# Gated cross-attention with a sparse expert layer on one core: expert selection on logits in other steps, first normalisation on ScalarE

## The chip, the core and the metric

The kernel runs on one core of a Trainium2 chip. Its five engines work side by side and meet through semaphores: TensorE (PE), VectorE (DVE), ScalarE (ACT), GpSimd (POOL) and SyncE (SP, which here only issues transfers). The metric is the device time of one execution in microseconds, the median of the runs shown.

## The reference

There are 2048 tokens of 256 numbers (two batches of 1024). The block computes

```
x = x + tanh(g_xattn) * attention(layernorm(x), context, mask)     # 16 heads of 16, 77 keys
x = x + tanh(g_ffn)   * experts(layernorm(x))

experts(x): logits = x @ gate_w                # 8 experts
            p = softmax(logits); top 2 of p; weights p1/(p1+p2), p2/(p1+p2)
            out = sum over the two: weight * gelu(x @ w1[e]) @ w2[e]   # 256 -> 1024 -> 256
```

`layernorm` subtracts the mean and divides by the root of the variance plus 1e-5, with no gain. The weight of the first expert is 1/(1 + exp(l2 - l1)) in terms of the two largest logits, that of the second exp(l2 - l1) times it.

## The kernel before, in words

The tokens are 16 tiles of 128. The **attention stage** is one software pipeline of 24 steps, written out in full; `step(s, u, grp)` is called on every engine for s = 0 to 23 with u = s modulo 4 (`attention_steps`, L312). There is no planner: an engine executes its instructions in the order in which its own `step` issues them, and waits on semaphores. In step s there are at work: tile s (first normalisation, transposition, query projection), tile s-1 (scores, at the end of TensorE's step), tile s-2 (softmax), tile s-3 (transposed probabilities, values, residual, second statistics), tile s-4 (second normalisation, into `rows`) and tile s-5 (its transposition and the gate logits). Each step also prepares two of the 32 slices of the expert weights, which are split into a high and a low half-precision part.

What a step does on each engine, with the lines that matter here, in order:

- VectorE: `normalise` of tile s (L1062; in steps with u=2 it was done at the end of the step before); at u=3 of a group `give_slots` (L1036 to L1055); at u=1 `shift_logits` (L950, L952); score maximum and shift of tile s-2 (L1107, L1114); low part of the transposed tile s (L1121); the rows of tile s-4 (L1133), which wait for `rstd2`; reciprocal, attention output, residual and second statistics of tile s-3 (L1139 to L1156); the logit copy of tile s-5 (L1160); the low part of a weight slice if u is not 1 (L1164); low part of the queries (L1174); at u=1 `select_experts` (L973 to L1016).
- ScalarE: copies out of the transposed probabilities of tile s-3 (L577, L579), the second normalised tile (L598), the high part of the transposed tile s (L607); the high parts of two weight slices (L585), which wait until GpSimd and VectorE have finished the slices before; at u=1 the Exp of the routing (L620); the Exp of the softmax (L624); the high part of the queries (L632); the scaling of one weight slice, or two at u=1 (L639).
- GpSimd: scatters if due (below); the low part of the weight slice that ScalarE has scaled (L513), four pieces, or eight at u=1; then `rstd2` of tile s-3 (L525, L527).
- TensorE: at u=2 the matmuls that count each expert's tokens (L808, L811), between the query projection (L798) and the scores (L825, L831).

Every four tiles form a **group**. Its routing chooses two experts per token, counts, gives each token a row in its expert's region of `token_rows` in main memory and **scatters** its row there twice: `scatter(k, g)` (L482) issues two indirect transfers from GpSimd's queue for tile k of group g, L485. So a group has eight of them. Before, scatters 0 and 1 are issued at u=3 and scatters 2 and 3 at the following u=0 (the last group: all four at u=3, in step 23). The groups' selections fall in steps 9, 13, 17 and 21.

After step 23 VectorE works out which expert each block of 128 rows belongs to, SP pads the regions, waits for all scatters, and loads the first blocks. The **expert stage** (L838 on) then runs 39 blocks through TensorE, two at a time first.

In the prologue GpSimd computes `rstd1`, the inverse deviation of four tiles at a time (`inverse_deviation`, L450), the first four tiles before step 0 and the others at the end of its step 1.

```python
if grp is not None and u == 3:                 # GpSimd, before
    pool.wait_ge(xn2_ready, (grp + 1) * GT)
    pool.wait_ge(slots_ready, grp + 1)
    ...
    scatter(0, grp)
    scatter(1, grp)
...
if u == 0 and s >= 3 * GT:
    pool.wait_ge(xn2_ready, min(s - GT, NT))
    scatter(2, s // GT - 3)
    scatter(3, s // GT - 3)
```

## Time and profile before

| what | value |
|---|---|
| median of 3 runs | 461.39 us (459.45 to 462.69) |
| the profiled execution | 465.59 us, span in the trace 463.7 us |
| mean granted TensorE clock | 0.844 of full |
| TensorE busy | 368.3 us (79% of the span) |
| VectorE busy | 271.8 us (59%) |
| ScalarE busy | 191.5 us (41%) |
| GpSimd busy | 177.6 us (38%) |
| attention stage, with the last scatter | 0 to about 219 us |
| expert stage | about 222 us to the end |

Busy shares are means over two stages with different limits. Times in the trace are counted from the start of the span. An engine is "idle before" an instruction from the end of the one before it; the arrow names what ended that. "xN" joins N like instructions in a row into one line. The slices of the profile's page show VectorE at seven to nine tenths or more from 23 to 175 us and TensorE at nine tenths or more from 232 us on; TensorE stands at nought or a tenth in two slices around 203 to 220 us.

### The profile page before, as it was taken

Reading aid. Unit: us, or ns where it says so; the run is one execution under the profiler, and the core shown is the slowest. Engines: PE = TensorE matmul, PEld = TensorE weight load, DVE = VectorE, ACT = ScalarE, POOL = GpSimd, SP = SyncE. Lnnn points to the kernel's source line nnn. Section 1 sums busy time; section 2 is a strip of 40 time slices with the busy share of each in tenths; the row PEclk is TensorE's granted clock in tenths of the full one; section 3 lists DMA queues with packets and bytes.
Section 4 is the critical chain, followed back from the end, with each engine's and each line's share of the span. In section 5 each row is a group of like instructions: output and inputs, shape, how many; then the busy total and the mean of one; then the engine's idle time right before and its main releaser. Section 6 shows DMA issues by size and latency. Waiting matters only on the chain.

```text
span 463.7 us, 10378 instructions
## 1 busy us (share of the span) xinstructions
PE 368.3 (79%) x3458; PEld 322.9 (70%) x3458; DVE 271.8 (59%) x692; ACT 191.5 (41%) x348; POOL 177.6 (38%) x258
## 2 busy tenths in 40 slices
PE   0634886988788698810799999999999999999990
PEld 0524775877677577710599998999989998877770
DVE  1279876798997998772355555544444455543320
ACT  1355867685676575200333333333333333132210
POOL 7238325445484576375002223333322222241221
PEclk9965959586686669555599999999999999999996
DMA  5997980000021021134302222223333322231201
GB/s 175 317 376 251 364 283 11 13 13 13 12 84 47 0 72 60 46 118 165 94 26 47 47 47 47 47 49 52 56 55 62 49 36 36 36 59 26 24 13 23
DMA packets 31143, 38.84 MB, mean 84 GB/s; under 512 B 3435, under 2 KB 27960, under 8 KB 31096
## 3 DMA queue, kind: packets, MB, share of 16 engines
q1 hardware_dynamic: 22856, 28.38, 19.3%
q0 software_dynamic: 7248, 9.72, 11.7%
q8 instruction: 32, 0.52, 0.5%
q10 hardware_dynamic: 992, 0.09, 0.2%
q14 instruction: 15, 0.12, 0.1%
HBM read 25.28 MB, written 12.90 MB: 82 GB/s over the span
## 4 chain that ended last, share of the span: by engine, by line
PE 59%; DVE 17%; issue 8%; POOL 5%; DMA 4%; ACT 3%; SPq 1%; POOLq 0%; DVEq 0%; ACTq 0%
PE pS L873 24%; PE pP L892 22%; PE pO L732 4%; POOL W L513 3%; DVE mx L1107 2%; DMA prob<-in_v_b 2%; POOL token_rows L485 2%; DVE prob L1114 2%; PE pT L798 2%; DVE qT L1174 1%; ACT W L585 1%; DVE xn L1062 1%; PE pP L723 1%; PE pO L850 1%; PE pO L787 1%
## 5 line engine op out<-in xcount | busy, mean ns | idle before, releaser
L540 POOL DMA_INDIRECT out<-rows,blk_tok x39 | 60.9, 1563 | 179.6 <-ACT rows L661 150.7
L873 PE MATMUL pS<-probT,W 128*128 128x256 f16 (+1 forms) x1104 | 116.3, 261 | 0.0
L873 PEld LDWEIGHTS pS<-probT,W 128*128 x1104 | 98.7, 99 | 14.8 <-issue 0.7
L892 PE MATMUL pP<-W,hidS 128*128 x936 | 105.9, 273 | 3.4 <-issue 2.9
L892 PEld LDWEIGHTS pP<-W,hidS 128*128 128x128 f16 x936 | 90.8, 98 | 15.0 <-issue 4.3
L1266 DVE CAST hidS<-prob 128x512 f16<-128x512 f32 x78 | 33.6, 431 | 96.7 <-PE pP L892 78.6
L513 POOL TENSOR_TENSOR W<-W 128x256 f16<-128x256 f32 x80 | 54.4, 713 | 71.7 <-ACT W L639 71.6
L652 ACT ACTIVATE prob<-pS 128x512 f32<-128x512 f32 x78 | 46.7, 598 | 60.4 <-PE pS L873 60.4
L1268 DVE TENSOR_TENSOR hidS<-prob,hidS 128x512 f16<-128x512 f32 x78 | 54.0, 693 | 2.7
L661 ACT ACTIVATE rows<-pP,blk_w 128x256 f32<-128x256 f32 x39 | 16.8, 472 | 93.2 <-PE pP L892 93.2
L732 PE MATMUL pO<-vbd,probT 128*128 128x51 f32 (+1 forms) x320 | 50.6, 318 | 0.0
L732 PEld LDWEIGHTS pO<-vbd,probT 128*128 128x128 f32 (+1 forms) x320 | 49.2, 238 | 0.2
L585 ACT ACTIVATE W<-W 128x1024 f16<-128x1024 f32 x32 | 32.0, 1048 | 16.6 <-POOL W L513 16.3
L723 PE MATMUL pP<-ident,prob 128*128 128x128 f32 (+1 forms) x160 | 32.5, 352 | 6.8 <-ACT prob L624 5.8
L485 POOL DMA_INDIRECT token_rows<-rows,sloti x32 | 32.1, 1003 | 10.1 <-issue 10.1
L798 PE MATMUL pT<-xnT,wqs 128*128 128x128 f16 x192 | 19.6, 276 | 19.3 <-DVE xnT L1121 19.3
L723 PEld LDWEIGHTS pP<-ident,prob 128*128 128x128 f32 (+1 forms) x160 | 24.1, 179 | 11.2 <-ACT prob L624 6.5
L798 PEld LDWEIGHTS pT<-xnT,wqs 128*128 128x128 f16 x192 | 17.2, 132 | 20.9 <-DVE xnT L1121 20.8
L1114 DVE TENSOR_TENSOR prob<-pS,mx 128x616 f32<-128x616 f32 x32 | 25.3, 794 | 0.6
L577 ACT ACTIVATE probT<-pP 128x512 f32<-128x512 f32 (+1 forms) x48 | 22.4, 491 | 6.0 <-PE pP L723 5.6
L624 ACT ACTIVATE prob<-prob 128x1232 f32<-128x1232 f32 x16 | 19.6, 1224 | 12.8 <-DVE prob L1114 12.8
L1107 DVE TENSOR_REDUCE mx<-pS 128x16 f32<-128x1232 f32 x16 | 22.9, 1431 | 0.0
(170 smaller groups left out, 379.7 us busy)
## 6 DMA issues: line engine op xcount, KB each, us to landing
W<-in_w SPq DMA_DIRECT2D x16, 1024.0 KB, 5.9
rows<-token_rows SPq DMA_DIRECT2D x39, 132.5 KB, 2.5
X<-in_x SPq DMA_DIRECT2D x4, 512.0 KB, 10.7
out<-X SPq DMA_DIRECT2D x16, 128.0 KB, 1.7
token_rows<-W SPq DMA_DIRECT2D x8, 132.5 KB, 3.0
out<-rows,blk_tok POOLq DMA_INDIRECT x39, 3.9
token_rows<-rows,sloti POOLq DMA_INDIRECT x32, 2.6
prob<-in_wkT SPq DMA_DIRECT2D x1, 256.0 KB
```

The costliest lines, as they stand in the source:

```text
L485: pool.indirect_dma_start(out=xs[:, :], out_offset=bass.IndirectOffsetOnAxis(ap=sloti[:, g % 2, c, k:k + 1], axis=0), in_=rows[:, g % 2 * ...
L513: ins = pool.tensor_tensor(W[:, s * 2 + c, 1, n:n + PIECE], Wf[:, s * 2 + c + 2, n:n + PIECE], W[:, s * 2 + c, 0, n:n + PIECE], ALU.subtract)
L540: pool.indirect_dma_start(out=out[:, :], out_offset=bass.IndirectOffsetOnAxis(ap=blk_tok[:, n:n + 1], axis=0), in_=yb[:, i % 2, h, :], in_ ...
L585: act.activation(W[:, at(s * 2 + c), 0, :].rearrange("p o f -> p (o f)"), Wf[:, at(s * 2 + c + 2), :].rearrange("p o f -> p (o f)"), ACT.C ...
L652: act.activation(hid[:, n % NS, :], hbank[n % NS][:, 0:512], ACT.Gelu_apprx_tanh, scale=1.0 / WSCALE).then_inc(h_act, 1)
L723: mm = pe.transpose(pP[0:n, r % 2, (c - 4 * r) * P:(c - 4 * r + 1) * P], prob[:, ap, c * P:c * P + n], ident[:, :])
L732: mm = pe.matmul(pO[:, head0[c] * VW:(head0[c] + CH) * VW], probT[0:n, c * P:(c + 1) * P], vbd[0:n, at(b), c, :].rearrange("p o n -> p (o ...
L798: mm = pe.matmul(pQ[:, g * P:(g + 1) * P], wqs[:, ws, k, g * P:(g + 1) * P], xnT[:, a, xp, k, :], start=(n == 0), stop=(n == 3 * KD - 1))
L873: mm = pe.matmul(hbank[s % NS][:, m * w:(m + 1) * w], We[:, at(e), k, ws, f * P:(f + 1) * P].rearrange("p o n -> p (o n)"), xT[:, xp, k, : ...
L892: mm = pe.matmul(ybank[i % 2][:, h * D:(h + 1) * D], hidS[:, s % NS, hp, m * w + h * P:m * w + (h + 1) * P], We[:, at(e), 2 + f // (KF // ...
L1114: dve.tensor_tensor(shifted[:, r0:r0 + 2, :, :], scores[:, r0:r0 + 2, :, :], peak[:, r0:r0 + 2, :].rearrange("p r (h o) -> p r h o", o=1). ...
L1268: dve.tensor_tensor(hidS[:, n, 1, :], hid[:, n, :], hidS[:, n, 0, :], ALU.subtract).then_inc(h_lo, 1)
```

## The change

Four things are edited.

1. *The first normalisation* of a tile becomes one ScalarE activation, scale `rstd1`, bias `shift1` = -mean * rstd1. Tile 0 is done before step 0, tile s+1 in step s between the queries' high part (L632) and the scaling of the weight slice (L639). GpSimd makes `shift1` in `inverse_deviation`, with two more operations for each four tiles. VectorE's `normalise` goes.
2. *The selection* compares logits, not probabilities: the chosen logit is pushed down by 1e30 before the second maximum. The shift, the sum, its reciprocal and the product with it go; the difference `gap` of the two maxima comes, and ScalarE's Exp is taken of it (128x4, not 128x32). It runs at the end of VectorE's step with u=0 (steps 8, 12, 16, 20); the shares of the two experts are worked out in `share_out` at the end of u=1.
3. *The slots* are given at u=2 instead of u=3, TensorE's counting matmuls come at u=1 instead of u=2.
4. *The scatters* 0 and 1 of a group are issued at u=2; scatter 2 at u=3 ahead of L513, scatter 3 at u=3 behind L513 and ahead of `rstd2`. This holds for the last group too.

```diff
@@ attention_steps
-                step(s, s % UNROLL, s // UNROLL - 2 if s > 2 * UNROLL and s % UNROLL > 0 else None)
+                step(s, s % UNROLL, s // UNROLL - 2 if s >= 2 * UNROLL else None)
@@ GpSimd, inverse_deviation
                 pool.tensor_tensor(rstd1[:, q], ve1[:, q], neghalf[:, q], ALU.pow).then_inc(rstd1_done, 1)
+                pool.tensor_scalar(nmean1[:, q], mv1[:, q, 0], -1.0, None, ALU.mult).then_inc(nmean1_done, 1)
+                pool.wait_ge(rstd1_done, c + 1)
+                pool.wait_ge(nmean1_done, c + 1)
+                pool.tensor_tensor(shift1[:, q], nmean1[:, q], rstd1[:, q], ALU.mult).then_inc(shift1_done, 1)
@@ GpSimd, step
-                if grp is not None and u == 3:
-                    pool.wait_ge(xn2_ready, (grp + 1) * GT)
+                if grp is not None and u == 2:
+                    pool.wait_ge(xn2_ready, min(s - GT, NT))
                     pool.wait_ge(slots_ready, grp + 1)
                     pool.wait_ge(row_meta, grp * 2 + 2)
...
                     scatter(0, grp)
                     scatter(1, grp)
-                    if grp == NT // GT - 1:
-                        scatter(2, grp)
-                        scatter(3, grp)
-                if u == 0 and s >= 3 * GT:
+                if grp is not None and u == 3:
                     pool.wait_ge(xn2_ready, min(s - GT, NT))
-                    scatter(2, s // GT - 3)
-                    scatter(3, s // GT - 3)
+                    scatter(2, grp)
                 if live(s):
                     pool.wait_ge(w_scaled, s + 1)
...
                         ins.then_inc(w_lo, 1)
+                if grp is not None and u == 3:
+                    pool.wait_ge(xn2_ready, min(s - GT + 1, NT))
+                    scatter(3, grp)
@@ ScalarE
+            def normalise(t):
+                act.wait_ge(shift1_done, 1 if t < NT // 4 else 4)
+                if some(t - 1):
+                    act.wait_ge(xnT_ps, t - 1)
+                act.activation(xn[:, t % 2, :], X[:, t, :], ACT.Identity, scale=rstd1[:, t:t + 1],
+                               bias=shift1[:, t:t + 1]).then_inc(xn_ready, 1)
+            normalise(0)
...
-                    act.wait_ge(route_done, grp * 26 + 2)
-                    act.activation(rt["exp"][:, :, :], rt["shift"][:, :, :], ACT.Exp).then_inc(exp_ready, 1)
+                    act.wait_ge(gap_ready, grp + 1)
+                    act.activation(rv["odds"][:, :], rv["gap"][:, :], ACT.Exp).then_inc(exp_ready, 1)
...
+                if live(s + 1):
+                    normalise(s + 1)
@@ TensorE
-                if grp is not None and u == 2:
+                if grp is not None and u == 1:
                     pe.wait_ge(pick_ready, grp + 1)
@@ VectorE, select_experts (the softmax's operations removed)
+                dve.wait_ge(logit_sb, t0 + GT)
+                done(dve.tensor_reduce(V["m1"][:, :], lg, AX.X, ALU.max))
+                after()
+                done(dve.tensor_tensor(R["eq"][:, :, :], lg, wide(V["m1"][:, :]), ALU.is_equal))
...
+                done(dve.scalar_tensor_tensor(out=R["rest"][:, :, :], in0=oh1, scalar=TAKEN, in1=lg,
                                               op0=ALU.mult, op1=ALU.add))
...
+                dve.tensor_tensor(V["gap"][:, :], V["m2"][:, :], V["m1"][:, :], ALU.subtract).then_inc(gap_ready, 1)
...
                 dve.tensor_tensor(pick16[:, :, :], oh1, oh2, ALU.add).then_inc(pick_ready, 1)
@@ VectorE, new
+            def share_out(g, t0):
+                dve.wait_ge(exp_ready, g + 1)
+                done(dve.tensor_scalar(V["ws"][:, :], V["odds"][:, :], 1.0, None, ALU.add))
+                after()
+                done(dve.reciprocal(V["rws"][:, :], V["ws"][:, :]))
+                after()
+                dve.tensor_scalar(comb[:, 0, :], V["rws"][:, :], gffn[:, 0:1], None, ALU.mult).then_inc(first_share, 1)
+                done(dve.scalar_tensor_tensor(out=comb[:, 1, :], in0=V["odds"][:, :], scalar=gffn[:, 0:1],
+                                              in1=V["rws"][:, :], op0=ALU.mult, op1=ALU.mult))
+                dve.wait_ge(first_share, g + 1)
+                dve.tensor_tensor(R["w1"][:, :, :], oh1, wide(comb[:, 0, :]), ALU.mult).then_inc(share_done, 1)
+                after()
+                dve.tensor_tensor(R["w2"][:, :, :], oh2, wide(comb[:, 1, :]), ALU.mult).then_inc(share_done, 1)
@@ VectorE, step
-                if live(s) and u != 2:
-                    dve.wait_ge(rstd1_done, 1 if isinstance(s, int) and s < NT // 4 else 4)
-                    normalise(s, u % 2)
-                if grp is not None and u == 3:
-                    give_slots(grp, s - (2 * UNROLL + 3))
-                if grp is not None and u == 1:
-                    shift_logits(grp, s - (2 * UNROLL + 1))
+                if grp is not None and u == 2:
+                    give_slots(grp, grp * GT)
...
-                if live(s) and u == 1:
-                    normalise(s + 1, (u + 1) % 2)
...
+                if grp is not None and u == 0:
+                    select_experts(grp, grp * GT)
                 if grp is not None and u == 1:
-                    select_experts(grp, s - (2 * UNROLL + 1))
+                    share_out(grp, grp * GT)
```

## Rows read from the trace of the kernel before

**Rows 1.** Stretches: length, busy of PE, PEld, DVE, ACT, POOL; granted clock, DMA, GB/s

```profile
122.00:164.00 42.00, 33.91 (x329) 30.10 (x328) 37.89 (x94) 28.50 (x51) 25.96 (x38) 0.70 0.12 40
197.00:224.00 27.00, 2.64 (x22) 2.09 (x22) 11.86 (x63) 0.61 (x3) 15.48 (x17) 0.50 0.42 142
```

**Rows 2.** Timeline of VectorE, steps 9 to 14: start, duration, engine, line, operation

```profile
100.57 1.43 DVE L1107 TENSOR_REDUCE mx<-pS 128x16 f32<-128x1232 f32 x1
...
107.67 0.60 DVE L1174 SCALAR_TENSOR_TENSOR qT<-pT,qb,qT 128x128 f16<-128x128 f32 x2
...
109.60 0.64 DVE L984 TENSOR_TENSOR rt_c<-rt_eq,desc 128x32 f32<-128x32 f32 x1
...
115.45 1.43 DVE L1107 TENSOR_REDUCE mx<-pS 128x16 f32<-128x1232 f32 x1
...
117.64 0.41 DVE L1121 TENSOR_TENSOR xnT<-pT,xnT 128x256 f16<-128x256 f32 x1
...
136.61 0.40 DVE L1133 TENSOR_SCALAR rows<-X,mv,rstd 128x256 f32<-128x256 f32 x1
...
140.07 0.60 DVE L1174 SCALAR_TENSOR_TENSOR qT<-pT,qb,qT 128x128 f16<-128x128 f32 x2
...
157.23 1.43 DVE L1107 TENSOR_REDUCE mx<-pS 128x16 f32<-128x1232 f32 x1
```

**Rows 3.** Timeline of GpSimd, steps 9 to 11

```profile
109.52 5.06 POOL L513 TENSOR_TENSOR W<-W 128x256 f16<-128x256 f32 x8 [7.46 <-ACT W L639]
...
114.86 0.57 POOL L527 TENSOR_TENSOR rstd<-ve,neghalf 128x1 f32<-128x1 f32 x1
121.56 3.12 POOL L513 TENSOR_TENSOR W<-W 128x256 f16<-128x256 f32 x4 [6.13 <-ACT W L639]
...
126.41 1.26 POOL L485 DMA_INDIRECT token_rows<-rows,sloti  x1 [0.67 <-issue]
...
130.50 0.96 POOL L485 DMA_INDIRECT token_rows<-rows,sloti  x1 [0.30 <-issue]
```

**Rows 4.** Timeline of ScalarE and GpSimd, steps 3 and 4

```profile
51.61 2.69 POOL L513 TENSOR_TENSOR W<-W 128x256 f16<-128x256 f32 x4 [4.78 <-ACT W L639]
...
54.41 2.00 ACT L585 ACTIVATE W<-W 128x1024 f16<-128x1024 f32 x2 [0.98 <-POOL W L513]
...
57.94 1.05 ACT L639 ACTIVATE W<-W 128x1024 f32<-128x1024 f32 x1
```

**Rows 5.** Groups by line, 0 to 210 us: count, busy us, mean ns, idle before

```profile
L585 ACT ACTIVATE W<-W 128x1024 f16<-128x1024 f32 x32 | 32.0, 1048 | 16.6 <-POOL W L513 16.3
...
L632 ACT ACTIVATE qT<-pT,qb 128x128 f16<-128x128 f32 x32 | 9.8, 358 | 9.2 <-PE pT L798 9.1
...
L1062 DVE TENSOR_SCALAR xn<-X,mv,rstd 128x256 f32<-128x256 f32 x16 | 9.3, 584 | 0.0
```

**Rows 6.** Timeline of VectorE, the last group's routing

```profile
198.40 0.17 DVE L1160 COPY logit<-pO 128x8 f32<-128x8 f32 x1 [2.20 <-PE pO L787]
...
199.97 0.19 DVE L980 TENSOR_REDUCE rv_m<-rt_p 128x4 f32<-128x32 f32 x1
...
202.43 0.18 DVE L1004 TENSOR_TENSOR pick<-chosen 128x32 bf16<-128x32 bf16 x1
...
204.87 0.16 DVE L1055 TENSOR_SCALAR sloti<-slot 128x8 int32<-128x8 f32 x1
```

**Rows 7.** Timeline of VectorE, steps 16 to 19

```profile
177.19 0.45 DVE L1133 TENSOR_SCALAR rows<-X,mv,rstd 128x256 f32<-128x256 f32 x1
...
180.94 1.43 DVE L1107 TENSOR_REDUCE mx<-pS 128x16 f32<-128x1232 f32 x1
...
195.72 0.41 DVE L1133 TENSOR_SCALAR rows<-X,mv,rstd 128x256 f32<-128x256 f32 x1
```

**Rows 8.** Timeline of GpSimd, first and last of the last group's eight scatters

```profile
207.08 0.99 POOL L485 DMA_INDIRECT token_rows<-rows,sloti  x1 [0.16 <-issue]
...
215.97 0.96 POOL L485 DMA_INDIRECT token_rows<-rows,sloti  x1 [0.30 <-issue]
```

More of the change, by code:

```diff
@@ L19 @@
 MASKED = -1.0e30
+TAKEN = -1.0e30
 UNROLL = 4
@@ L174, in flamingo_moe_block @@
         rt = {n: sb("rt_" + n, [P, GT, E], F32) for n in
-              ("shift", "exp", "p", "eq", "c", "p2", "rank", "s1", "s2", "w1", "w2")}
+              ("eq", "c", "rest", "rank", "s1", "s2", "w1", "w2")}
         rv = {n: sb("rv_" + n, [P, GT], F32) for n in
-              ("max", "sum", "rsum", "m1", "f1", "m2", "f2", "ws", "rws")}
+              ("m1", "f1", "m2", "f2", "gap", "odds", "ws", "rws")}
         chosen = sb("chosen", [P, 2, NT, E], BF16)
@@ L279, in flamingo_moe_block @@
         route_done = sem("route_done")
+        gap_ready = sem("gap_ready")
         exp_ready = sem("exp_ready")
@@ L939, in _ @@
             dve.wait_ge(qb_done, 1)
[L941 removed]
+            SELECT = 11
+            SHARE = 14
+            ROUTE = 20
             def wide(v):
                 return v.rearrange("p (t o) -> p t o", o=1).broadcast_to([P, GT, E])
[L946 to L952 removed]
             def select_experts(g, t0):
                 R, V = rt, rv
[L957 to L958 removed]
+                base = g * ROUTE
+                n = 0
                 def done(ins):
@@ L966, in after @@
                     dve.wait_ge(route_done, base + n)
+                lg = logit[:, at(t0, GT), :]
                 dsc = desc[:, :].rearrange("p (o e) -> p o e", o=1).broadcast_to([P, GT, E])
@@ L1004, in select_experts, with done, after @@
                 dve.tensor_tensor(pick16[:, :, :], oh1, oh2, ALU.add).then_inc(pick_ready, 1)
-                done(dve.tensor_tensor(V["ws"][:, :], V["m1"][:, :], V["m2"][:, :], ALU.add))
+                assert n == SELECT, n
+            def share_out(g, t0):
+                R, V = rt, rv
+                base = g * ROUTE
+                n = SELECT
+                def done(ins):
+                    nonlocal n
+                    n += 1
+                    ins.then_inc(route_done, 1)
+                def after():
+                    dve.wait_ge(route_done, base + n)
+                oh1 = chosen[:, 0, at(t0, GT), :]
+                oh2 = chosen[:, 1, at(t0, GT), :]
+                dve.wait_ge(exp_ready, g + 1)
+                done(dve.tensor_scalar(V["ws"][:, :], V["odds"][:, :], 1.0, None, ALU.add))
                 after()
```

50 lines of the change are left out of this document (14 added, 36 removed).

## The prediction, written before the changed kernel was run

> **What bounds the kernel now.** I read the busy shares by stretch first, then the chain of waits, then the timelines of VectorE, GpSimd and ScalarE, step by step. A step works on several tiles at once; u is the step modulo 4, group g is tiles 4g to 4g+3, and "step 12's normalised rows" means the instruction of L1133 issued in step 12. In the middle of the attention stage VectorE is busy 37.9 of 42 us, GpSimd 26.0, ScalarE 28.5; in the 27 us before the expert stage TensorE does 2.6 us of work [rows 1]. The expert stage from 224 us on is TensorE's own and none of its lines is edited, so what the change is worth is how much earlier or later the last scatter to `token_rows` goes out. That scatter starts at 215.97 and is the last of a GpSimd queue [rows 8].
>
> Two things are to be seen ahead of it. First, four steps with one group take 41.78 us: the score maximum L1107 of step 10 starts at 115.45, that of step 14 at 157.23 [rows 2]. In between VectorE spends 7.2 us on one piece (from the end of L1174, 108.27, to 115.45: the normalisation and the selection of group 0), swollen because GpSimd's eight pieces of L513 run at the same time: L984 takes 0.64 us there [rows 2], while in the last group, alone, the operations follow each other at 0.22 us (L980 at 199.97, eleven further steps of the same kind to the pick-up of `pick16` at 202.43; the logit copy before it at 198.40) [rows 6]. Second, in steps 3 to 6 it is not VectorE but a loop of ScalarE and GpSimd: L513 starts at 51.61, releases the next L585 at 54.41, and the scaling L639 that releases the next L513 starts at 57.94 [rows 4], 7.4 us a step.
>
> **The change part by part.**
>
> *The normalisation moves from VectorE to ScalarE.* VectorE loses sixteen L1062 of 584 ns on the mean, 9.3 us in all [rows 5]; one beside L513, as in step 9, takes up to 0.87. ScalarE gains one 128x256 operation with a pointer for scale and one for bias, between L632 and L639, so inside the loop of [rows 4]. The trace has no such operation. From below: 0.36 us, L632's mean at half the width, with a bias. From above: that plus 128 columns at the slope between L632 and L585, (1048 - 358)/896 = 0.77 ns, so 0.46 us [rows 5]. I take 0.36, as an operation's start waits for less than its predecessor's whole duration in this queue. The Trainium skill, ScalarE: Activation LUTs, section What ACT_TABLE_LOAD costs, gives 280 ns and 0.833 ns a column with a bias pointer: 0.49 us, an estimate; if all fourteen steps paid the 0.13 us more, the sum would be 1.8 us longer. No run here shows the operation yet. In steps 3 to 6 the loop is the bound, so each step is longer by 0.36. In the prologue the two operations of GpSimd per quarter (about 0.5 us, three times in step 1) lie in its idle time before L513 of step 2, and tiles 1 and 2 no longer wait for VectorE, which gives some 0.7 us back. Four steps at 0.36 less 0.7, and what TensorE's later start costs there, make it +0.6 us carried into step 9.
>
> *The selection works on logits, in step u=0 and not at the end of u=1.* Before: 2 operations and an Exp, then 18 (reductions, products, comparisons, shares). After: 12 to the pick with one more (`gap`) beside them, at the end of u=0; 6 for the shares at the end of u=1, 1.0 us; slots at u=2, 1.4 to 1.9 us as now. The selection's price lies between 2.75 us (12 at 0.22) and 4.8 us (all beside L513). In step 8 GpSimd runs four pieces of L513 at that time: 3.9. In step 12 they come late and mostly pass: 2.9. In steps 16 and 20 there are none: 2.8. The Exp and TensorE's rank matmuls hide behind the other steps of their queues. So VectorE needs some 3 us less for a group and 2.5 to 3 less for four normalisations.
>
> In step 9, L1107 starts at 100.57 now; with 3.9 put in front and 0.87 + 0.57 (normalisation, shift) gone, and the 0.6, at about 103.7. From L1107 to the end of L1121 is 2.6 us (115.45 to 118.05) [rows 2], then projection 1.5, L632 about 1, normalisation 0.36, two L639 2.0: step 9's L513 starts at about 111.2 instead of 109.52 [rows 3]. L632 ends 2.4 us before that, at 108.8, L1174 a microsecond later, then come 1.0 for the shares and 1.8 for the slots: step 10's L1107 starts at about 112.7 instead of 115.45, 2.75 us early.
>
> *The scatters move from u=3 and the following u=0 to u=2 and u=3.* This is where that gain goes. GpSimd runs in order, and `rstd2` of a tile, for which step s+1's normalised rows wait on VectorE, stands behind them. A group's eight scatters cost 1.26 us each (four from 126.41 to 131.46, the end of the one that starts at 130.50) [rows 3]. Four of them now follow straight on the eight pieces of L513 of u=1, ahead of step u=2's L513. Two stand in u=3 ahead of its L513, and two between it and `rstd2`. There is idle time: 6.1 us before step 10's L513 [rows 3]; but it exists because VectorE's selection holds everything else up, and shrinks to some 4.2 us (`rstd2` through at 117.2, L639 of step 10 at 121.4). The loop of a group, from one eight-piece L513 to the next, is then:
> L513 5.1, `rstd2` 0.9, first issue 0.8, four scatters 5.1, L513 2.8 [rows 3]; L585, L624, L632 and L639 with the normalisation 3.5 + 0.36 + 1.05 + 0.2 = 5.1 [rows 4]; L513 2.8, two scatters 2.7, `rstd2` 0.9; VectorE from the rows to the end of L1174 4.1 (136.61 to 140.67) [rows 2]; selection 2.9; L1107 to L1121 2.6; projection, L632, normalisation, two L639 4.6 and hand-overs 0.6. Sum: 41.0; with TensorE at 1.2 GHz behind it, as it must be for part of these steps (granted clock 0.70 of full on the mean [rows 1]), up to 42. Against 41.78 now: **the VectorE time saved turns into waits for `rstd2`**, about 1.3 us in step 10, 1.7 in step 11, 3.4 in step 12 (VectorE ready for the rows at 134.8, `rstd2` at 138.2), and the like in 14 to 16.
>
> *The tail.* The eight-piece L513 of step 13 starts at 111.2 + 41.5 = 152.7; the first part of the loop's sum, 26.2, and 0.5 of hand-overs lead to `rstd2` of tile 12, so the rows of step 16 start at 179.4 instead of 177.19: +2.2 [rows 7]. Then: from those rows to L1107 of tile 15 it is 3.75 us now [rows 7]; after, 2.3 us of the step's own work (the 4.1 without the splits of weights and queries) and 2.8 of selection, which now stands in front of L1107 instead of behind it: +1.4. From L1107 to the last normalised rows it is 14.8 us now [rows 7], hidden selection included; GpSimd's stand-in rows and four scatters of group 2 now stand in front of the last `rstd2`: +0.4. From the last logit copy to the slots: L980 now comes 1.57 us after the logit copy [rows 6], after the change its like comes 0.2 us after, with 0.1 for `gap`: -1.3. The first scatter of the last group now waits for GpSimd until 207.08, 2.05 us after the slots (204.87 + 0.16); after, the group before is through, and 1.0 is left: -1.0 [rows 6, 8]. Sum: +2.2 + 1.4 + 0.4 - 1.3 - 1.0 = +1.7, say **+1.5 us**. The pads on SP's queue start after the slots too and end before the scatters do, as now.
>
> Against the profiled 465.59 us that is 467.1; the median of the runs, 461.39, lies 4.2 lower, so 462.9.
>
> **The rivals.**
>
> *Faster: the scatters fit.* For it: VectorE at 90%, GpSimd idle for 6.1 us at the very place, 3 us of selection and 2.5 of normalisation gone per group. If `rstd2` is in time, the waits of 6.4 us per group vanish; the ScalarE-GpSimd loop (three steps at 7.4, one at 10.9 for its second L639 and four more pieces of L513, with the normalisation 34.5 us for four) and TensorE at 1.2 GHz then hold, so about 4 us a group comes through, twice, and 2 of the tail's 2.2: -10 + 1.5, or 453. Against it: the sum of the loop above. Half of it would be 458.
>
> *Slower: the ScalarE-GpSimd loop binds in every step.* Each of steps 2 to 15 then pays for the normalisation on ScalarE: 14 x 0.46 = 6.4 us, of which the sum above already holds about 1.5. That is +1.5 + 4.9, or 467.8. It decides where L585 waits for L513 in nearly all steps, as in 3 to 6. Against it: the middle steps have ScalarE busy only 28.5 of 42 us [rows 1].
>
> *Slower by a lock.* Of the scatters of step 11 the first takes 1.26 us and the last 0.96 [rows 3], so GpSimd gives way to VectorE little. The Trainium skill, SBUF — State Buffer, section SBUF: two separate sides, says a VectorE operation in a two-port mode locks GpSimd out of writing descriptors for its whole duration; that speaks against putting scatters into denser VectorE steps. Worked out from rows: if each of the eight scatters of the three groups before the last took the 0.3 us more that parts 1.26 from 0.96, and two thirds of that lay on the chain, it would be +4.8 + 1.5, or 467.7.
>
> **How the numbers follow.** Forecast (within about 4.6 us of now) 0.58; scatters fit, wholly or to more than half 0.22; one of the slower two 0.20 (0.13 and 0.07: the lock shows in one scatter, not in the next). One per cent, 4.6 us, is about what runs of this kernel can tell from no change; those shown spread over 3.2 us. Range: the unknown prices (selection 2.75 to 4.8, normalisation 0.36 to 0.46) move the sum by about 3 us either way, 460 to 466; to leave out no more than 2 in 10 it reaches to 455 towards the first rival and to 468 for the second.
>
> **What would show it.** Right: VectorE's idle time before the normalised rows (now L1133) ends on `rstd2` (now L527) in steps 10, 11, 12 and 14, 15, 16, 1 to 4 us each; the distance of step 10's L1107 to step 14's stays between 40 and 43 us; the last group's scatters start 1 us after the slots; GpSimd's queue between 197 and 207 us has gaps. Wrong: that distance under 39 us (first rival), or L585 waiting for L513 in nearly every step (second), or scatters well above 1.3 us apart (third). If the last logit copy comes before 198.4, the tail's sum has failed.

## The result: 464.77 us, and where the changed kernel spends it

The changed kernel takes 464.77 us in the median of 6 runs (464.24 to 466.9), the kernel before beside it 460.81 (458.73 to 462.69): ratio 1.0097, 95% interval 1.0061 to 1.0133. A second, larger comparison on another chip, e5 below, gives 1.0087 (1.0065 to 1.011). So the change costs 3.7 to 4.0 us. Ratios and spreads here leave disturbed executions out, so a ratio is not always the quotient of the medians beside it.

The profiled execution of the changed kernel took 465.07 us (span 463.3, mean granted clock 0.832). Line numbers have moved: L1107 is now L1126, L1133 L1152, L1160 L1179, L1055 L1088, L513 L520, L527 L537, L485 L496, L585 L605, L632 L652, L639 L661. The normalisation on ScalarE is L582.

VectorE's timeline of the changed kernel, steps 10 to 12, 14, 16, 18 and the last group's routing (start, duration, engine, line, operation, in brackets the idle time before it and what ended it):

```profile
111.58 1.43 DVE L1126 TENSOR_REDUCE mx<-pS 128x16 f32<-128x1232 f32 x1
...
119.64 1.43 DVE L1126 TENSOR_REDUCE mx<-pS 128x16 f32<-128x1232 f32 x1
...
124.77 0.41 DVE L1152 TENSOR_SCALAR rows<-X,mv,rstd 128x256 f32<-128x256 f32 x1 [1.22 <-POOL rstd L537]
...
127.00 0.26 DVE L1158 RECIPROCAL rsum<-pO 128x16 f32<-128x16 f32 x1 [1.82 <-PE pO L754]
...
130.67 1.43 DVE L1126 TENSOR_REDUCE mx<-pS 128x16 f32<-128x1232 f32 x1
...
136.34 0.41 DVE L1152 TENSOR_SCALAR rows<-X,mv,rstd 128x256 f32<-128x256 f32 x1 [2.37 <-POOL rstd L537]
...
153.09 1.43 DVE L1126 TENSOR_REDUCE mx<-pS 128x16 f32<-128x1232 f32 x1
...
178.16 0.41 DVE L1152 TENSOR_SCALAR rows<-X,mv,rstd 128x256 f32<-128x256 f32 x1 [2.38 <-POOL rstd L537]
...
183.24 1.43 DVE L1126 TENSOR_REDUCE mx<-pS 128x16 f32<-128x1232 f32 x1
...
198.46 0.41 DVE L1152 TENSOR_SCALAR rows<-X,mv,rstd 128x256 f32<-128x256 f32 x1 [0.97 <-POOL rstd L537]
...
201.15 0.17 DVE L1179 COPY logit<-pO 128x8 f32<-128x8 f32 x1 [2.20 <-PE pO L809]
...
206.22 0.17 DVE L1088 TENSOR_SCALAR sloti<-slot 128x8 int32<-128x8 f32 x1
```

Step 10's score maximum comes 3.87 us earlier than in [rows 2], step 14's 4.14 us earlier, and the distance between them is 41.51 us against 41.78: nothing was gained in the loop. The rows of step 16 are 0.97 later than in [rows 7], tile 15's maximum 2.30, the last rows 2.74. From the last logit copy to the slots (from start to start) it is 5.07 us against 6.47 in [rows 6].

GpSimd's timeline of the changed kernel, steps 9 to 12 and the last group:

```profile
109.64 5.14 POOL L520 TENSOR_TENSOR W<-W 128x256 f16<-128x256 f32 x8 [8.44 <-ACT W L661]
...
116.01 1.26 POOL L496 DMA_INDIRECT token_rows<-rows,sloti  x1 [0.23 <-issue]
...
120.35 0.96 POOL L496 DMA_INDIRECT token_rows<-rows,sloti  x1 [0.30 <-issue]
...
133.14 0.98 POOL L496 DMA_INDIRECT token_rows<-rows,sloti  x1 [0.16 <-issue]
...
135.74 0.57 POOL L537 TENSOR_TENSOR rstd<-ve,neghalf 128x1 f32<-128x1 f32 x1
...
207.22 1.00 POOL L496 DMA_INDIRECT token_rows<-rows,sloti  x1 [0.49 <-issue]
...
216.51 0.96 POOL L496 DMA_INDIRECT token_rows<-rows,sloti  x1 [0.30 <-issue]
```

Here is one thing that VectorE waits for: the scatters at 133.14 and after it stand ahead of L537 at 135.74, and the rows at 136.34 follow it. The last group's first scatter now starts 1.00 us after the start of the slots (2.21 in [rows 6, 8]). The longest wait by line between 20 and 215 us is GpSimd's for the scaling, 68.8 us; the next three (total, times, longest):

```profile
ACT W L605 <- POOL W L520: 19.7, 12, 5.0
DVE rsum L1158 <- PE pO L754: 14.6, 8, 4.2
DVE rows L1152 <- POOL rstd L537: 13.4, 9, 2.7
```

In the kernel before the first stood at 16.3 us in 9 waits, the second at 12.5 in 7, the third at 2.7 us in one. So VectorE waits for TensorE's `pO` even longer than for `rstd2`, and in step 11 for both, one after the other (124.77 and 127.00).

One reading makes all runs comparable. In the 14 profiled executions of this study, the time of the execution less the start of its last scatter lies between 247.7 and 249.6 us. So a kernel's time is its last scatter plus about 248.5, to 1.1 us, and what parts two kernels by more than that lies ahead of that scatter.

### The profile page after: what moved, and what is told of

It reads as the page before. It is cut to its first block, busy times and chain, and to the rows that moved or that the text cites. A ratio compares the mean times of both kernels' runs of the same rounds, so it can differ in the third digit from the quotient of the medians.

```text
span 463.3 us, 10381 instructions
## 1 busy us (share of the span) xinstructions
PE 376.3 (81%) x3458; PEld 330.3 (71%) x3458; DVE 257.7 (56%) x660; ACT 197.6 (43%) x364; POOL 179.1 (39%) x266
## 4 chain that ended last, share of the span: by engine, by line
PE 49%; POOL 17%; issue 14%; DMA 9%; DVE 3%; SPq 3%; ACT 2%; POOLq 0%; DVEq 0%; ACTq 0%
PE pS L895 24%; PE pP L914 22%; POOL W L520 9%; DMA W<-in_w 8%; POOL token_rows L496 6%; POOL rstd L537 2%; PE pO L872 1%; PE pO L754 1%; SPq L353 1%; PE pT L872 1%; DMA out<-rows,blk_tok 1%; POOL ve L535 1%; DMA token_rows<-rows,sloti 1%; SPq L361 1%; DMA rows<-token_rows 0%
## 5 line engine op out<-in xcount | busy, mean ns | idle before, releaser
L520 POOL TENSOR_TENSOR W<-W 128x256 f16<-128x256 f32 x80 | 52.1, 686 | 68.9 <-ACT W L661 68.8
L754 PE MATMUL pO<-vbd,probT 128*128 128x51 f32 (+1 forms) x320 | 56.6, 343 | 1.1 <-issue 1.1
L754 PEld LDWEIGHTS pO<-vbd,probT 128*128 128x128 f32 (+1 forms) x320 | 55.1, 263 | 1.4 <-issue 1.3
L745 PE MATMUL pP<-ident,prob 128*128 128x128 f32 (+1 forms) x160 | 34.0, 363 | 10.5 <-ACT prob L644 8.1
L605 ACT ACTIVATE W<-W 128x1024 f16<-128x1024 f32 x32 | 32.0, 1048 | 22.2 <-POOL W L520 19.7
L496 POOL DMA_INDIRECT token_rows<-rows,sloti x32 | 33.5, 1048 | 9.0 <-issue 9.0
L1133 DVE TENSOR_TENSOR prob<-pS,mx 128x616 f32<-128x616 f32 x32 | 25.3, 795 | 0.6
L1126 DVE TENSOR_REDUCE mx<-pS 128x16 f32<-128x1232 f32 x16 | 22.9, 1430 | 0.3 <-issue 0.3
```

Source lines behind the costliest of these rows:

```text
L496: pool.indirect_dma_start(out=xs[:, :], out_offset=bass.IndirectOffsetOnAxis(ap=sloti[:, g % 2, c, k:k + 1], axis=0), in_=rows[:, g % 2 * ...
L520: ins = pool.tensor_tensor(W[:, s * 2 + c, 1, n:n + PIECE], Wf[:, s * 2 + c + 2, n:n + PIECE], W[:, s * 2 + c, 0, n:n + PIECE], ALU.subtract)
L605: act.activation(W[:, at(s * 2 + c), 0, :].rearrange("p o f -> p (o f)"), Wf[:, at(s * 2 + c + 2), :].rearrange("p o f -> p (o f)"), ACT.C ...
L745: mm = pe.transpose(pP[0:n, r % 2, (c - 4 * r) * P:(c - 4 * r + 1) * P], prob[:, ap, c * P:c * P + n], ident[:, :])
L754: mm = pe.matmul(pO[:, head0[c] * VW:(head0[c] + CH) * VW], probT[0:n, c * P:(c + 1) * P], vbd[0:n, at(b), c, :].rearrange("p o n -> p (o ...
```

## The experiments

On each of three chips some kernels ran beside the kernel before (medians 462.44 of 29 runs for e1 to e4, 462.78 of 35 for e5 to e8, 462.46 of 24 for e9 to e12). The columns: median and runs, ratio with its interval, and from the one profile of each kernel the score maximum of steps 10 and 14, the last scatter, and VectorE's waits for `rstd2` between 20 and 215 us.

| Kernel | Median us | Ratio to before | Step 10 | Step 14 | Last scatter | Waits |
|---|---|---|---|---|---|---|
| e1 before, again | 462.66 (8) | 1.0009 (0.9975 to 1.0044) | 114.00 | 156.36 | 215.34 | 2.7 |
| e5 changed, again | 466.46 (12) | 1.0087 (1.0065 to 1.011) | 113.52 | 154.82 | 218.23 | 13.2 |
| e2 scatters behind `rstd2` | 463.39 (12) | 1.0034 (1.0005 to 1.0062) | 112.93 | 151.49 | 214.40 | 5.1 |
| e3 normalisation on VectorE | 468.43 (6) | 1.0145 (1.0112 to 1.0177) | 114.37 | 158.25 | 219.99 | 10.8 |
| e4 both | 463.25 (12) | 1.0025 (1.0003 to 1.0048) | 112.54 | 154.75 | 212.47 | 4.5 |
| e6 before, normalisation on ScalarE | 465.92 (12) | 1.0039 (1.0005 to 1.0073) | 115.58 | 155.84 | 217.31 | 3.1 |
| e7 e2, group 2's scatters earlier | 463.26 (12) | 1.0019 (0.9992 to 1.0047) | 112.89 | 153.58 | 214.41 | 5.6 |
| e8 e2, group 2's selection later | 463.02 (12) | 1.0009 (0.9977 to 1.0041) | 112.78 | 153.39 | 215.24 | 5.6 |
| e9 e7 and e8 together | 462.63 (12) | 1.001 (0.9983 to 1.0037) | 113.10 | 153.78 | 214.29 | 6.3 |
| e10 e9, normalisation on VectorE | 462.27 (12) | 0.9996 (0.997 to 1.0022) | 113.61 | 155.97 | 213.20 | 6.6 |
| e11 changed, scatters in their old places | 465.3 (7) | 1.0071 (1.0045 to 1.0098) | 112.21 | 153.35 | 215.63 | 4.8 |
| e12 e9, normalisation behind the scaling | **455.45 (6)** | **0.9864 (0.9835 to 0.9894)** | 112.24 | 150.11 | 207.62 | 7.2 |

**e1 and e5: the two kernels again, unedited.**

> The kernel before, unedited, for a second profile. The profiled execution of before took 465.59 us and its runs have a median of 460.81, while the changed kernel's profiled execution (465.07) lies at its median (464.77). If the first profile was simply a late one, this profile's last scatter starts 4 to 5 us before 215.97, and the difference has one place. If profiling itself lengthens this kernel, it starts at 215 to 217 again.

> The changed kernel, unedited, beside more runs of before on one chip. If the +4.0 us of the first medians stand, 466 beside a before of about 462.4; if the traces are right (last scatter at 216.5 against 215.3 to 216.0), the difference is 0.5 to 1.5 us, 463 to 464.

The cost stands: e5 is 3.7 us above the kernel before in the medians, the first of its two cases. The kernel before is spread more widely: 458.8 to 465.46 us beside e5, where the changed one stays between 464.15 and 468.05. Two profiles of each put the last scatter at 215.97 and 215.34 before, 216.51 and 218.23 after, 1.7 us apart on the mean. The profile of [rows 1 to 8] was a late (long) execution of its kernel, 4.8 us above the median beside the changed one; e1's lies 0.4 above its own, the two of the changed kernel 0.3 and 0.5. But e1's last scatter is only 0.63 us earlier, and not 4 to 5 as its first case had it; of the 2.55 us between the two executions, 1.92 lies behind that scatter. So most of what the first one was later by does not lie in the part that the change touches. The shorter executions of the kernel before tend to have the higher granted clock (the shortest of the 24 beside e9 to e12, 458.7 us, has 0.863; their mean is 0.844); the changed kernel's eighteen have 0.833 on the mean. Which of the two, clock or time, follows the other, no run shows.

**e2: the scatters of a step behind its `rstd2`.** In u=2 and u=3 GpSimd issues the subtraction and `rstd2` first and the four scatters after them.

```diff
-                    scatter(0, grp)
-                    scatter(1, grp)
-                if grp is not None and u == 3:
-                    pool.wait_ge(xn2_ready, min(s - GT, NT))
-                    scatter(2, grp)
...
-                if grp is not None and u == 3:
-                    pool.wait_ge(xn2_ready, min(s - GT + 1, NT))
-                    scatter(3, grp)
...
                     pool.tensor_tensor(rstd2[:, a, :], ve2[:, a, :], neghalf[:, 0:1], ALU.pow).then_inc(rstd2_done, 1)
+                if grp is not None and u == 2:
+                    first_scatters()
+                if grp is not None and u == 3:
+                    pool.wait_ge(xn2_ready, min(s - GT, NT))
+                    scatter(2, grp)
+                    pool.wait_ge(xn2_ready, min(s - GT + 1, NT))
+                    scatter(3, grp)
```

> The changed kernel with its scatters moved behind rstd2 of the same step (u=2: 0 and 1; u=3: 2 and 3). Theory 1 (rstd2 queued behind the scatters takes the gain): VectorE's 13.4 us of waits for rstd2 fall to those of step u=2, the distance from step 10's to step 14's score maximum falls from 41.5 to 38 us or less, the time by 4 to 8 us, to 457 to 461. Theory 2 (the normalisation on ScalarE lengthens the loop of ScalarE and GpSimd): within 1.5 us of the changed kernel.

The waits for `rstd2` fall from 13.4 to 5.1 us: the wait that the prediction named is real. In time it is worth 0.5%, some 2.5 us, where the first theory had 4 to 8. The loop falls from 41.5 to 38.56 us, but e7, e8 and e9 below issue the same instructions up to step 14, and theirs takes 40.6 to 40.7. The rest is one step of this one execution, which is shown with e11. Part comes back in the tail. GpSimd's timeline of e2, group 2's eight scatters and the last group's first:

```profile
194.58 1.14 POOL L496 DMA_INDIRECT token_rows<-rows,sloti  x1 [0.19 <-issue]
...
203.63 1.04 POOL L496 DMA_INDIRECT token_rows<-rows,sloti  x1 [0.30 <-issue]
204.69 0.21 POOL L510 TENSOR_TENSOR held<-neghalf 128x1 f32<-128x1 f32 x1
205.06 1.45 POOL L496 DMA_INDIRECT token_rows<-rows,sloti  x1 [0.16 <-issue]
```

The slots were there at 202.06; the first scatter of the last group waited 3 us for those of group 2.

**e3 and e4: the normalisation back on VectorE**, on the changed kernel and on e2.

```diff
-                if live(s + 1):
-                    normalise(s + 1)          # ScalarE, ahead of L661
+                if live(s) and u != 2:
+                    normalise(s, u % 2)       # VectorE, at the head of the step
+                if live(s) and u == 1:
+                    normalise(s + 1, (u + 1) % 2)
```

> The changed kernel with the first normalisation back on VectorE as before, without the shifts on GpSimd. Theory 1: the waits for rstd2 govern, within 2 us of the changed kernel. Theory 2: each of 14 steps is shorter by the 0.5 us that the normalisation takes in ScalarE's queue, 3 to 7 us faster, 458 to 462.

> Both edits: scatters behind rstd2 and the normalisation back on VectorE. Theory 1: as e2 or 1 to 3 us slower, since VectorE then has the normalisation in its full steps. Theory 2: as e3, 458 to 462. If both costs are real and add up, it is the fastest of the four, 454 to 458.

Taken back with the scatters ahead of `rstd2`, the normalisation makes the kernel slower still (1.0145, its interval just above that of e5), where the second theory had it 3 to 7 us faster; so moving it did relieve VectorE there. With the scatters behind, it makes no difference (463.39 and 463.25).

**e6: the kernel before with this one part of the change.**

```diff
+                if live(s + 1):
+                    normalise(s + 1)          # ScalarE, between L632 and L639
-                    normalise(s, u % 2)       # VectorE
```

> The kernel before with one part of the change alone: the first normalisation on ScalarE, shifts on GpSimd. Theory 1: VectorE is the bound of the middle steps there and nothing queues in front of rstd2, so the 0.4 to 0.9 us per step come through in about 8 steps and 0.5 us is lost in the 5 early ones: 1 to 4 us faster than before, 458 to 461. Theory 2: the 0.5 us in ScalarE's queue cost 3 us or more, 465 or above.

VectorE gives up sixteen operations, and the kernel is slower by 0.39%, which is only just clear of no difference (1.0005); the median is in the second theory's case (465 or above). TensorE's timeline of e6 in step 4 shows where:

```profile
50.63 1.97 PE L743 MATMUL pP<-ident,prob 128*128 128x128 f32 x8 [2.69 <-ACT prob L642]
...
53.97 4.35 PE L752 MATMUL pO<-vbd,probT 128*128 128x51 f32 x20
```

and of the changed kernel:

```profile
46.15 0.57 PE L853 MATMUL pS<-kbd,qT 32*128 32x154 f16 x24
49.41 1.97 PE L745 MATMUL pP<-ident,prob 128*128 128x128 f32 x8 [2.69 <-ACT prob L644]
...
52.75 4.35 PE L754 MATMUL pO<-vbd,probT 128*128 128x51 f32 x20
```

The same eight transposes in e1, the kernel before:

```profile
49.79 1.09 PE L723 MATMUL pP<-ident,prob 128*128 128x128 f32 x8 [0.21 <-ACT prob L624]
...
53.23 4.34 PE L732 MATMUL pO<-vbd,probT 128*128 128x51 f32 x20
```

TensorE finishes step 4's scores, waits 2.69 us for the Exp, and then the eight transposes take 1.97 us and not 1.09: the lower of its two clock levels, 1.2 GHz for 2.4. All eight executions with the normalisation ahead of the scaling (the changed kernel twice, e2, e6 to e9, e11) show a wait of 2.44 to 2.70 us here, and transposes of 1.97 us (1.49 in e2); the other six executions show waits of 0.21 to 0.88 and 1.09 or 1.10 us. The slow twenty matmuls of `pO` are no mark of the change, though: e1 has them too (4.34 us), where the first profile of the same kernel has 2.33.

The wait of step 4 has a cause besides the normalisation's place. The subtraction ahead of it did not wait for ScalarE's scaling but for GpSimd itself, for the operations that make `rstd1` and `shift1`. The changed kernel first, then the kernel before:

```profile
40.99 1.05 ACT L661 ACTIVATE W<-W 128x1024 f32<-128x1024 f32 x1
...
43.42 0.20 POOL L467 TENSOR_TENSOR shift<-nmean,rstd 128x4 f32<-128x4 f32 x1
43.57 2.55 POOL L520 TENSOR_TENSOR W<-W 128x256 f16<-128x256 f32 x4
```

```profile
44.28 2.55 POOL L513 TENSOR_TENSOR W<-W 128x256 f16<-128x256 f32 x4 [2.00 <-ACT W L639]
```

In the changed kernel the scaling was done at 42.04, and the subtraction came 1.53 us later. Of the fourteen executions five lack `shift1`, and all five have the short wait; of the nine that have it, only e12 does (0.66). No run takes `shift1` off GpSimd with the normalisation left on ScalarE.

**e7, e8 and e9: the tail.** Group 2's first two scatters ahead of `rstd2` in step 18 (e7), group 2's selection in step 17 with its Exp behind the softmax's (e8), both (e9).

```diff
+                if grp == 2 and u == 2:       # e7: ahead of the subtraction
+                    first_scatters()
+                if grp == 2 and u == 1:       # e8: behind the shift of the next tile
+                    select_experts(grp, grp * GT)
```

> The scatters behind rstd2 for groups 0 and 1 (as in e2), but group 2's first two ahead of it as in the changed kernel. In e2's trace group 2's scatters ran from 194.6 to 204.7 and the last group's first had to wait until 205.1, 3 us after its slots. Now they start near 190: the last scatter 1 to 2 us before e2's 214.4, the time 1 to 2 us below e2 (463.4), 461.5 to 462.5. If the last logit copy is later by as much, the same as e2.

> e2 with the selection of group 2 moved from the end of step 16, in front of the last tile's score maximum, to step 17 behind its shift (and the Exp of the gap behind the softmax's). Theory 1 (the selection stands on the chain of the tail): the last logit copy comes 2 to 2.8 us earlier than e2's 196.96, the last scatter 2 us earlier, 461 to 462. If the tail has slack there, the same as e2 within 0.7 us.

> The changed kernel with three edits together: scatters behind rstd2 of their step, group 2's first two ahead of rstd2 in step 18, group 2's selection in step 17. Apart, the second left slots 1.0 us ahead of the first scatter (204.11, 205.11), the third gave the last logit copy at 197.8 and slots at 202.9 but group 2's scatters held the last group up to 205.9. If the routing of the last group and the queue ahead of it are what sets the end, both gains add: slots at 202.5 to 203.5, first scatter 1.0 later, last scatter at 212.5 to 213.5, and a time 1 to 2 us below either alone, a ratio to the kernel before of 0.995 to 0.999. If the end of the scatters is set by GpSimd's total work instead, what is moved ahead comes back as a later rstd2: last scatter at 214 to 215, ratio 0.999 to 1.003.

None is told from e2 by its interval. In e9 the slots come at 203.98 and the last scatter at 214.29: the two gains don't add, the case that its expectation named second.

**e10, e11 and e12: e9 with the normalisation on VectorE, the changed kernel with its scatters in their old places, and e9 with the normalisation behind the scaling.**

```diff
 e11 -                if grp is not None and u == 2:     # scatters of tiles 0 and 1, ahead of L520
 e11 -                if grp is not None and u == 3:     # those of tiles 2 and 3
 e11 +                if grp is not None and u == (2 if grp == NT // GT - 1 else 3):   # all four in the last group
 e11 +                if u == 0 and s >= 3 * GT and s < 6 * GT:    # scatters of tiles 2 and 3, groups 0 to 2
```

```diff
 e12 -                if live(s + 1):
 e12 -                    normalise(s + 1)
                          last = act.activation(Wf..., Wf..., ACT.Copy, scale=WSCALE)
                      last.then_inc(w_scaled, 1)
 e12 +                if live(s + 1):
 e12 +                    normalise(s + 1)
```

> The same three edits, and the first normalisation back on VectorE. If the normalisation on ScalarE lengthens the loop of ScalarE and GpSimd in steps 3 to 8 (16 x 0.59 us, 0.50 in the queue), this one is 1 to 3 us faster than the kernel with the three edits alone: step 10's score maximum 0.5 to 1 us earlier, last scatter at 211 to 212.5, ratio to the kernel before 0.990 to 0.996. If both places cost the same, as with the scatters behind rstd2 alone (463.39 and 463.25), the two differ by less than 1 us. If VectorE is still the bound, it is 1 to 5 us slower, as with the scatters ahead of rstd2 (468.43 and 464.9).

> The changed kernel with its scatters where the kernel before has them: two in u=3 and two in the following u=0 for groups 0 to 2, ahead of L513's like in the queue; the last group's stay in u=2. Selection and normalisation stay as changed. If the wait for rstd2 behind the earlier scatters costs the time (first theory), VectorE's waits for rstd2 fall from 13.4 us to under 6, the four steps from step 10's score maximum to step 14's from 41.5 to 38 to 40, and the time by 2 to 4 us: ratio 0.999 to 1.004. If the normalisation on ScalarE costs it (second theory), the ratio stays at 1.006 to 1.010 with waits for the weights' low half of 20 us or more on ScalarE.

> The three edits, and on ScalarE the next tile's normalisation issued behind the scaling of the weights and not ahead of it. If its 0.5 us ahead of the scaling delays GpSimd's subtraction in each of steps 3 to 8, this gives 1 to 3 us against the kernel with the three edits alone: step 10's score maximum about 1.5 us earlier. If TensorE's transposes of the next tile then come late (they wait for the normalised tile, now 1.0 to 2.0 us later), it is the same or 1 to 3 us slower.

e10 is e9 again within the noise. e11 speaks against the first theory as I had put it: with the scatters in their old places the waits for `rstd2` are down to 4.8 us, but the loop stays at 41.14 us and the ratio at 1.0071, within the intervals of the changed kernel. Taking the wait away does not give its time back; something else holds the loop at the same length. The second theory had the ratio right, but ScalarE's waits for the low half are 15.3 us and not 20 or more.

What holds it is seen in step 11. VectorE's timeline of e11 there, and of e2:

```profile
127.63 0.26 DVE L1159 RECIPROCAL rsum<-pO 128x16 f32<-128x16 f32 x1 [3.12 <-PE pO L755]
```

```profile
126.03 0.26 DVE L1159 RECIPROCAL rsum<-pO 128x16 f32<-128x16 f32 x1 [0.80 <-PE pO L755]
```

In the changed kernel VectorE waits 1.22 us for `rstd2` and then 1.82 for `pO`; in e11 not at all for `rstd2` and 3.12 for `pO`. In both it is 11.0 us from the score maximum of step 11 to that of step 12, as in e5, e7, e8 and e9, where TensorE waited 1.23 or 1.24 us for the Exp ahead of the step's transposes. In e2 and e12 it did not wait there, and the same distance is 8.66 and 8.15 us (8.09 before). So in this step the wait for `rstd2` lies wholly within the one for TensorE.

e12 shows what can be had. Moving one 0.59 us operation behind another in ScalarE's queue is worth 7.2 us in the medians against e9 (455.45 to 462.63, with no run of the two overlapping), two to seven times what was expected. Against e10, where VectorE does it, it is 6.8, and e12 is the only kernel here whose interval lies wholly below 1 (0.9835 to 0.9894). TensorE's timeline of e9, steps 4 and 11 to 12:

```profile
50.45 1.97 PE L752 MATMUL pP<-ident,prob 128*128 128x128 f32 x8 [2.69 <-ACT prob L649]
...
53.79 4.35 PE L761 MATMUL pO<-vbd,probT 128*128 128x51 f32 x20
...
119.59 1.97 PE L752 MATMUL pP<-ident,prob 128*128 128x128 f32 x8 [1.24 <-ACT prob L649]
...
123.29 3.49 PE L761 MATMUL pO<-vbd,probT 128*128 128x51 f32 x16
```

The same of e12:

```profile
49.11 1.10 PE L752 MATMUL pP<-ident,prob 128*128 128x128 f32 x8 [0.66 <-ACT prob L649]
...
52.03 2.33 PE L761 MATMUL pO<-vbd,probT 128*128 128x51 f32 x20
...
117.47 1.97 PE L752 MATMUL pP<-ident,prob 128*128 128x128 f32 x8
...
121.10 1.89 PE L761 MATMUL pO<-vbd,probT 128*128 128x51 f32 x16
```

And three stretches of each (length, busy PE, PEld, DVE, ACT, POOL with instructions, granted clock, DMA, GB/s), e9 first:

```profile
44.00:60.00 16.00, 12.84 (x127) 11.80 (x129) 10.49 (x20) 11.46 (x22) 6.31 (x12) 0.70 1.04 367
114.00:132.00 18.00, 16.37 (x138) 14.09 (x137) 12.96 (x28) 12.32 (x20) 10.91 (x18) 0.54 0.13 45
154.00:172.00 18.00, 16.34 (x140) 14.10 (x140) 12.97 (x26) 11.77 (x19) 11.23 (x18) 0.56 0.13 45
```

```profile
44.00:60.00 16.00, 12.14 (x149) 10.39 (x148) 13.50 (x26) 14.38 (x28) 7.27 (x13) 0.93 0.96 344
114.00:132.00 18.00, 16.32 (x164) 14.08 (x164) 16.06 (x33) 15.70 (x28) 12.45 (x21) 0.73 0.13 46
154.00:172.00 18.00, 16.73 (x186) 14.09 (x183) 15.34 (x33) 14.42 (x29) 13.41 (x19) 0.79 0.16 56
```

From 114 to 132 us TensorE is busy equally long in both, 16.4 and 16.3 us, but gets through 138 instructions in the one and 164 in the other. In e9 it waits 1.24 us for the Exp at 119.59, and the clock stays low through the step's twenty matmuls of `pO` and the projection; in e12 it goes from the scores to the transposes without a wait, and by 121.10 the sixteen matmuls shown take 1.89 us against 3.49. The gain lies in these steps: by the starts of the score maximum it is 0.86 us up to step 10, 2.8 from step 10 to 14 (37.87 against 40.68), 3.15 from there to tile 15, and nothing behind (last scatter 6.67 us earlier). The 2.8 is one step, that from 11 to 12 (8.15 us against 11.03), and e2 shows that one execution can have most of it without this edit; the difference of the medians does not rest on that.

ScalarE's queue in e12, step 5, shows how little had to change:

```profile
56.79 1.05 ACT L666 ACTIVATE W<-W 128x1024 f32<-128x1024 f32 x1
57.74 0.59 ACT L585 ACTIVATE xn<-X,shift,rstd 128x256 f32<-128x256 f32 x1
```

GpSimd's subtraction follows the scaling, ScalarE's next weight copy follows the subtraction, the Exp stands behind that copy, and TensorE waits for the Exp. What stands ahead of the scaling delays all of them; what stands behind it is off this ring. In step 10 this shows as a copy that starts at 116.42 in e9 and 114.29 in e12, behind a subtraction that waited for the scaling and starts at 111.16 and 109.09; 0.50 of these 2.07 us arise between L659 and the subtraction, the rest had gathered before. In step 4 the copy starts at 47.28 in e9 and 45.94 in e12, behind a subtraction at 44.60 and 43.27, but there the scaling had ended at 43.07 and 42.36 and GpSimd's own queue came last in both, so the place of the normalisation is not the whole cause of TensorE's 2.69 us. (In the changed kernel's first profile a weight load came last, at 46.24, just behind the subtraction; in e5 it was the subtraction.)

## Why the prediction came out as it did, step by step

**Held in number, and partly by luck: the loop.** The distance from step 10's score maximum to step 14's was put at 41.0 to 42 us; it is 41.51 (e5: 41.30). The waits for `rstd2` are in the steps where they were put, but shorter: 0.78, 1.22 and 2.37 us in steps 10 to 12 against 1.3, 1.7 and 3.4, and 1.40, 1.19 and 2.38 in 14 to 16, together 9.3 against 12.8; three others (0.41, 2.68 and 0.97) make the 13.4 of the view. Step 10's L1126 was put at 112.7 and starts at 111.58. The luck is that the sum did not hold what e11 shows to keep the loop as long without these waits (below).

**Held: the tail.** Its terms came out singly: from the rows of step 16 to tile 15's maximum 1.33 us more (put at 1.4), from there to the last rows 0.44 (0.4), from the last logit copy to the slots 1.40 less (1.3), from the slots to the first scatter 1.21 less (1.0), and in e5 the same to 0.02. The rows of step 16, put 2.2 later, are 0.97 later, in e5 2.68. GpSimd idles before the first scatter (2.90 us), and the last logit copy (forecast about 202.4) comes at 201.15, in e5 at 202.86. The last group's eight scatters take 0.40 us longer from first start to last (9.29 against 8.89), which the sum did not have. The whole sum was +1.5 us at the last scatter. It is +0.54 in one profile and +2.26 in the other; over two profiles of each kernel it is +1.7.

**Failed: the base of the sum.** The time moved by 3.7 to 4.0 us and not by 1.5. The failing step is "the median of the runs, 461.39, lies 4.2 lower, so 462.9": it treats the distance of one execution from its median as a constant that the changed kernel shares. It doesn't. The kernel before has early and late executions (458.8 to 465.46 beside e5), the profiled one was late, and the changed kernel has lost the early ones: its lowest run, 464.15, is above the median of before on every chip. A sum against a late profile hides that. Why the early ones are lost is not shown.

**Mis-sized: the normalisation on ScalarE.** I took 0.36 us, with 0.46 as the upper bound, from L632 and L585 [rows 5]. It takes 0.58 to 0.60. Three rows of ScalarE in the changed kernel, step 5:

```profile
58.41 0.62 ACT L652 ACTIVATE qT<-pT,qb 128x128 f16<-128x128 f32 x2 [1.25 <-PE pT L820]
58.93 0.60 ACT L582 ACTIVATE xn<-X,shift,rstd 128x256 f32<-128x256 f32 x1
59.42 1.05 ACT L661 ACTIVATE W<-W 128x1024 f32<-128x1024 f32 x1
```

The scaling starts 0.49 us after the normalisation does; that is its price in the queue. Both rows that I scaled from have fewer pointers than an operation with one for scale and one for bias (L632 a bias, L585 none); no run here varies the pointers alone. The Trainium skill, ScalarE: Activation LUTs, section What ACT_TABLE_LOAD costs, has it: 186 ns and 0.833 a column, about 93 ns more for each [128,1] pointer, and about 93 ns of overlap between neighbours. For 256 columns and two pointers that is an estimate of 585 ns, and the trace agrees with 0.58 to 0.60 and a start 0.49 later. In the prediction I had counted one pointer.

**Put at nothing: GpSimd's operations for `shift1`.** The text laid them into GpSimd's idle time before L513 of step 2. That time is 2.00 us. From the end of the eight-piece subtraction GpSimd was busy for 4.0 us before (38.29 to 42.28) and is for 7.1 in the changed kernel (36.46 to 43.57), where one operation for `rstd1` also takes 1.89 us and not 1.04. So the subtraction starts 1.53 us after its scaling, and the copy, the Exp and TensorE's transposes of step 4 follow it. What this costs in time no run shows.

**Misjudged: which limit holds the loop.** The forecast said that VectorE's saved time turns into waits for `rstd2`. The waits are there, but e11 removes most of them and the loop keeps its length, and in step 11 they lie within the wait for TensorE's `pO`. Issued behind `rstd2`, the scatters give back some 2.5 of the 3.7 to 4.0 us (e2), and with the two edits of e9 the kernel is at 1.001. What the forecast left out lies near the one that I gave 0.13 as the first of the slower rivals: the ring of ScalarE and GpSimd pays for the normalisation. Against the kernel before that is a gain forgone more than a cost, for with the normalisation back on VectorE e4 and e10 are no faster than e2 and e9; behind the scaling it is worth 7.2 us (e12). The rival had 4.9 us over the sum, and its working was not right. It is not fourteen times 0.46 us: sixteen times 0.5 us is 8 us in a queue that has idle time, and the sign named for it came only in part (12 waits of ScalarE for the subtraction, against 9 before). It shows where TensorE is left waiting and runs at 1.2 GHz through a step that then takes 10 us and not 7.3 (transposes at 49.41 and 59.45 in the changed kernel, at 49.11 and 56.44 in e12). The text put TensorE at 1.2 GHz "as it must be for part of these steps" and allowed up to 1 us of the loop for it; the step from 11 to 12 alone takes 11.03 us against 8.09 before.

**Not seen: the lock.** Group 0's four scatters of u=2 take 5.30 us from the first start to the last end (116.01 to 121.31) where the sum had 5.1, its two pairs of u=3 2.48 and 2.25 where the sum had 2.7. That rival's 2.4 us a group was not paid. No experiment varied VectorE's work beside the scatters, so what makes single ones start 1.5 us apart stays open.

What also stays open: the clock's part rests on rows of one or two profiles for each kernel; no run sets the clock by itself. And the changed kernel with the late normalisation alone, without the edits of e9, was not run, so how much of e12's gain needs them is not known.

## What to carry to other kernels

An operation moved to a less busy engine is paid for by its place in that engine's queue: find the instruction there that another engine waits for, and put the newcomer behind it. Count what the move adds to a third engine too: here GpSimd's operations for `shift1` filled an idle time that was thought large enough. Before a sum is made against one profiled execution, ask whether it is an early or a late one of its kernel, for the offset to the median need not carry over. A wait that appears where it was predicted is not yet the limit; take it away and see whether the loop gets shorter.

## What the runs showed of the hardware that was not expected

- The same work on TensorE takes about twice as long at the lower clock level: twenty matmuls of 128x51 in f32 took 4.35 us in e9, behind a wait of 2.69 us, and 2.33 in e12, behind one of 0.66. An Exp that came 1.35 us later (49.19 in e9, 47.84 in e12) was followed by a step 2.7 us longer. The length of one wait does not settle the level: in e1 the twenty took 4.34 us behind waits of 0.21, 0.85 and 0.65, and in the changed kernel's step 15 the transposes still took 1.09 us right behind a wait of 2.77, and the sixteen matmuls after them 3.50.
- An ACTIVATE of 128x256 with pointers for scale and bias takes 0.59 us, and the next one starts 0.49 after it did.
- The kernel before, unedited, spreads over 6.7 us beside e5 (33 runs), the changed kernel there over 3.9 (12 runs), e12 over 2.6 (6 runs).
